# A fused embedding, attention and FFN kernel: where the second LayerNorm's tiles are normalised

## What was changed

GpSimd normalises one tile per step instead of two on every second: the first tile of a pair right after the pair's deviation, the second in the next step behind that step's division. `SHORT_NORM` goes from 12 to 10, so GpSimd normalises tiles 0 to 9. Tiles 10, 11 and 15 are normalised by VectorE, tiles 12, 13 and 14 by ScalarE as `rstd * h1 + shift`, for which GpSimd computes `shift = -mean * rstd`. The transposed tiles 12 and 14 go to PSUM bank 3 and no longer wait for the tile before them. The statistics of tile 15 are read from PSUM, ahead of its copy to SBUF. VectorE's work of the last steps is written out in another order. The idle matmuls ahead of the last transposes go from 5 and 7 (tiles 14, 15) to 2, 2 and 3 (tiles 13, 14, 15), and into bank 2.

```diff
@@ -78,11 +78,13 @@
 ROUNDED_BY_SCALAR = [4, 5]
 SCALAR_OUTPUT = [("shift", 0), ("shift", 1), ("shift", 2), ("round", 4), ("shift", 3), ("round", 5), ("shift", 4), ("shift", 5)]
 
-SHORT_NORM = QTILES - 4
+SHORT_NORM = QTILES - 6
+NORM_BY_SCALAR = (QTILES - 4, QTILES - 3, QTILES - 2)
+LAST = QTILES - 1
 
 WARM_B = (9, 0, 2)
 WARM_D = (2, 4, 2)
-WARM_E = (5, 7)
+WARM_E = (2, 2, 3)
 WARM_F = (13, 16, 1)
 WARM_G = (16, 9, 6)
 
@@ -272,6 +274,7 @@
         mv2 = sb("mv2", [128, QTILES, 2])
         var2 = sb("var2", [128, QTILES])
         rstd2 = sb("rstd2", [128, QTILES])
+        shift2 = sb("shift2", [128, QTILES])
         xln = sb("xln", [128, 4, EMB])
         xt = view(arena_c, 0, [2, TOKENS], HALF)
         xmaxs = sb("xmaxs", [HALF, 2, QTILES])
@@ -340,8 +343,8 @@
         wout_done, std_ready, lnt_taken, g_done, spread_by_scalar = (
             sem(n) for n in ("wout_done", "std_ready", "lnt_taken", "g_done", "spread_by_scalar"))
         p_ready, pt_taken, ot_saved = (sem(n) for n in ("p_ready", "pt_taken", "ot_saved"))
-        h1_by_scalar, xt_saved, cs_sqrt, csrow_saved, w1_by_scalar, x_by_scalar, w1t_saved, gelu_done, hh_by_scalar, yu_by_scalar, h1_shifted = (
-            sem(n) for n in ("h1_by_scalar", "xt_saved", "cs_sqrt", "csrow_saved", "w1_by_scalar", "x_by_scalar", "w1t_saved", "gelu_done", "hh_by_scalar", "yu_by_scalar", "h1_shifted"))
+        xln_by_scalar, h1_by_scalar, xt_saved, cs_sqrt, csrow_saved, w1_by_scalar, x_by_scalar, w1t_saved, gelu_done, hh_by_scalar, yu_by_scalar, h1_shifted = (
+            sem(n) for n in ("xln_by_scalar", "h1_by_scalar", "xt_saved", "cs_sqrt", "csrow_saved", "w1_by_scalar", "x_by_scalar", "w1t_saved", "gelu_done", "hh_by_scalar", "yu_by_scalar", "h1_shifted"))
 
         block = ctx.enter_context(nc.Block())
         made = {}
@@ -389,9 +392,13 @@
         def new_cols(i):
             return slice(TILE * i, min(TILE * (i + 1), TOKENS))
 
+        def norm_steps(i):
+
+            return SHORT_NORM + sum(3 if n in NORM_BY_SCALAR else 2 for n in range(SHORT_NORM, i + 1))
+
         def xt_bank(i):
 
-            return PS[0:HALF, 7, 0:256]
+            return PS[0:HALF, 3 if i >= QTILES - 4 and i % 2 == 0 else 7, 0:256]
 
         def scores_of(i, n):
 
@@ -473,6 +480,11 @@
                 pool.wait_ge(rden_done, i + 1)
                 pool.tensor_tensor(prob[:, i % 3, :, :], prob[:, i % 3, :, :], rden[:, i % 2, :].rearrange("p (n a) -> p n a", a=1).to_broadcast([128, 4, KEYS]), ALU.mult).then_inc(p_divided, 1)
 
+            def normalise_tile(n):
+                if n >= 4:
+                    pool.wait_ge(xt_ready, n - 3)
+                pool.tensor_scalar(xln[:, n % 4, :], h1[:, n, :], mv2[:, n, 0:1], rstd2[:, n:n + 1], ALU.subtract, ALU.mult).then_inc(xln_ready, 1)
+
             def normalise_pair(i):
 
                 a = i - 1
@@ -481,18 +493,18 @@
                 pool.wait_ge(norm_step, i)
                 pool.tensor_tensor(rstd2[:, a:i + 1], var2[:, a:i + 1], minus_half[:, :].to_broadcast([128, 2]), ALU.pow).then_inc(norm_step, 1)
                 pool.wait_ge(norm_step, i + 1)
-                for n in (a, i):
-                    if n >= 4:
-                        pool.wait_ge(xt_ready, n - 3)
-                    pool.tensor_scalar(xln[:, n % 4, :], h1[:, n, :], mv2[:, n, 0:1], rstd2[:, n:n + 1], ALU.subtract, ALU.mult).then_inc(xln_ready, 1)
+                normalise_tile(a)
 
             def deviation(i):
 
-                done = SHORT_NORM + 2 * (i - SHORT_NORM)
+                done = norm_steps(i - 1)
                 pool.wait_ge(stats2_ready, i + 1)
                 pool.tensor_scalar(var2[:, i:i + 1], mv2[:, i, 1:2], 1.0, 1e-5, ALU.mult, ALU.add).then_inc(norm_step, 1)
                 pool.wait_ge(norm_step, done + 1)
                 pool.tensor_tensor(rstd2[:, i:i + 1], var2[:, i:i + 1], minus_half[:, :], ALU.pow).then_inc(norm_step, 1)
+                if i in NORM_BY_SCALAR:
+                    pool.wait_ge(norm_step, done + 2)
+                    pool.tensor_scalar(shift2[:, i:i + 1], mv2[:, i, 0:1], rstd2[:, i:i + 1], -1.0, ALU.mult, ALU.mult).then_inc(norm_step, 1)
 
             for step in range(QTILES + 4):
                 if 1 <= step <= QTILES:
@@ -500,7 +512,9 @@
                 i = step - 4
                 if 0 <= i < SHORT_NORM and i % 2:
                     normalise_pair(i)
-                elif i >= SHORT_NORM:
+                elif i >= 2 and i % 2 == 0 and i <= SHORT_NORM:
+                    normalise_tile(i - 1)
+                if i >= SHORT_NORM:
                     deviation(i)
 
 
@@ -728,11 +742,15 @@
                 if i < SHORT_NORM:
                     pe.wait_ge(xln_ready, i + 1)
                 else:
-                    if i >= QTILES - 2:
-                        keep_clock(3, WARM_E[i - (QTILES - 2)])
-                    pe.wait_ge(xln_by_vector, i - SHORT_NORM + 1)
-                if i >= 1:
-                    pe.wait_ge(xt_saved, 2 * i)
+                    if i >= QTILES - 3:
+                        keep_clock(2, WARM_E[i - (QTILES - 3)])
+                    if i in NORM_BY_SCALAR:
+                        pe.wait_ge(xln_by_scalar, NORM_BY_SCALAR.index(i) + 1)
+                    else:
+                        pe.wait_ge(xln_by_vector, i - SHORT_NORM + 1 if i < NORM_BY_SCALAR[0] else i - SHORT_NORM + 1 - len(NORM_BY_SCALAR))
+                before = i - 1 if i < QTILES - 4 else i - 2
+                if before >= 0:
+                    pe.wait_ge(xt_saved, 2 * (before + 1))
                 for c in range(2):
                     mm = pe.transpose(xt_bank(i)[:, 128 * c:128 * (c + 1)], xln[:, i % 4, HALF * c:HALF * (c + 1)], ident[:, :])
                 mm.then_inc(xt_ready, 1)
@@ -775,7 +793,7 @@
 
 
 
-            keep_clock(3, WARM_F[0])
+            keep_clock(2, WARM_F[0])
             pe.wait_ge(scale_step, 5)
             pe.transpose(PS[0:2, 1, 0:HALF], top[:, :], ident[0:HALF, 0:HALF]).then_inc(ext_ready, 1)
             pe.wait_ge(cs_step, 3)
@@ -922,7 +940,15 @@
             def save_h1(i):
                 if i >= FULL:
                     act.wait_ge(h1_ready, i + 1)
+                    if i == LAST:
+                        act.wait_ge(bn2_step, i + 1)
                     act.activation(h1[:, i, :], h1_bank(), ACT.Copy).then_inc(h1_by_scalar, 1)
+
+            def normalise_by_scalar(i):
+                if i in NORM_BY_SCALAR:
+                    act.wait_ge(norm_step, norm_steps(i))
+                    act.wait_ge(xt_ready, i - 3)
+                    act.activation(xln[:, i % 4, :], h1[:, i, :], ACT.Identity, scale=rstd2[:, i:i + 1], bias=shift2[:, i:i + 1]).then_inc(xln_by_scalar, 1)
 
             def exponentials_01(i):
                 exponentials(i, (0, 1))
@@ -933,7 +959,7 @@
             for step in range(QTILES + 5):
                 if step == QTILES + 4:
                     act.activation(warm[:, 0:1], eps_ln[:, :], ACT.Sqrt)
-                for stage, lag in ((save_h1, 4), (save_o, 3), (exponentials_01, 0), (save_pt, 2), (exponentials_23, 0)):
+                for stage, lag in ((save_h1, 4), (save_o, 3), (exponentials_01, 0), (save_pt, 2), (exponentials_23, 0), (normalise_by_scalar, 5)):
                     if 0 <= step - lag < QTILES:
                         stage(step - lag)
 
@@ -1134,15 +1160,20 @@
 
 
             def stats2(i):
-                wait_h1(dve, i + 1)
-                dve.bn_stats(bn2[:, i, :], h1[:, i, :]).then_inc(bn2_step, 1)
+                if i == LAST:
+                    dve.wait_ge(h1_ready, i + 1)
+                    dve.bn_stats(bn2[:, i, :], h1_bank()).then_inc(bn2_step, 1)
+                else:
+                    wait_h1(dve, i + 1)
+                    dve.bn_stats(bn2[:, i, :], h1[:, i, :]).then_inc(bn2_step, 1)
                 dve.wait_ge(bn2_step, i + 1)
                 dve.bn_aggr(mv2[:, i, :], bn2[:, i, :]).then_inc(stats2_ready, 1)
 
             def normalise2(i):
-                if i >= SHORT_NORM:
-                    dve.wait_ge(norm_step, SHORT_NORM + 2 * (i - SHORT_NORM) + 2)
+                if i >= SHORT_NORM and i not in NORM_BY_SCALAR:
+                    dve.wait_ge(norm_step, norm_steps(i))
                     dve.wait_ge(xt_ready, i - 3)
+                    wait_h1(dve, i + 1)
                     dve.tensor_scalar(xln[:, i % 4, :], h1[:, i, :], mv2[:, i, 0:1], rstd2[:, i:i + 1], ALU.subtract, ALU.mult).then_inc(xln_by_vector, 1)
 
             def save_xt(i):
@@ -1158,10 +1189,21 @@
                         cols = slice(TILE * first, min(TILE * last, TOKENS))
                         dve.tensor_reduce(xmins[:, :, n:n + 1], xt[:, :, cols], AX.X, ALU.min).then_inc(xext_done, 1)
 
-            for step in range(QTILES + 8):
+            for step in range(LAST + 4):
                 for stage, lag in ((bias_and_max, 0), (add_embedding, 4), (denominators, 1), (weight_extras, 1), (stats2, 4), (normalise2, 5), (save_xt, 7), (extrema, 8)):
                     if 0 <= step - lag < QTILES:
```

(11 more changed lines are left out.)

## What the kernel has to compute

```python
h = concat([tok(x, Wp, bp), txt(x_txt, ...)], axis=1)      # (16, 126, 192)
h = h + attn(layernorm(h), ...)                             # 5x5 neighbourhood attention, 4 heads of 24
h = h + ffn(layernorm(h), w1, b1, w2, b2)                   # 8-bit fake-quantised FFN, 768 wide

def layernorm(x, eps=1e-5):
    return (x - mean(x)) / sqrt(var(x) + eps)               # over the channels

def ffn(x, w1, b1, w2, b2):
    cs = power of two near sqrt(max|x|) / sqrt(max|w1|)     # per channel, over all tokens
    h = gelu(fake_quant(x / cs) @ fake_quant(w1 * cs).T + b1)
    return fake_quant(fake_quant(h) @ fake_quant(w2).T + b2)
```

## Where the time went without the edit

| | before |
|---|---|
| time, median of 3 runs | 160.37 us (160.32 to 160.39) |
| the profiled execution's own time | 161.12 us |
| its span in the trace | 159.3 us |
| TensorE matmuls (PE) busy | 129.8 us (81%) |
| VectorE (DVE) busy | 120.2 us (75%) |
| ScalarE (ACT) busy | 91.5 us (57%) |
| GpSimd (POOL) busy | 67.6 us (42%) |
| mean granted TensorE clock | 0.942 |
| chain that ended last, by engine | PE 34%, DVE 28%, POOL 19% |

### Its profile

One profiled execution on the slowest core, in us unless ns is written; L12 is line 12 of the kernel. 1 busy time (PEld: TensorE's weight loads), 2 busy tenths in 40 slices (PEclk: granted clock), 3 DMA queues, 4 the chain that ended last, 5 costly groups with the idle time before them and its releaser, 6 DMA issues.

```text
span 159.3 us, 3615 instructions
## 1 busy us (share of the span) xinstructions
PE 129.8 (81%) x1252; PEld 95.9 (60%) x1252; DVE 120.2 (75%) x453; ACT 91.5 (57%) x250; POOL 67.6 (42%) x108
## 2 busy tenths in 40 slices
PE   7879996899998997999999668995998887876100
PEld 7669972357866664667766448894342775775000
DVE  3039899884969985577887486887689979966793
ACT  3002312863659996578999561408699838910190
POOL 5002661200005469848999951079500027881000
PEclk9999999999999998589999999998799999999955
DMA  5899990000000000000000000000000000000037
GB/s 166 263 363 359 249 297 7 0 0 0 4 0 2 4 2 4 0 4 2 4 4 4 0 0 4 2 0 0 0 0 0 4 0 0 0 4 0 0 124 265
DMA packets 4469, 8.54 MB, mean 54 GB/s; under 512 B 507, under 2 KB 2651, under 8 KB 4452
## 3 DMA queue, kind: packets, MB, share of 16 engines
q1 hardware_dynamic: 4308, 7.73, 15.3%
q10 hardware_dynamic: 144, 0.59, 1.0%
HBM read 6.77 MB, written 1.55 MB: 52 GB/s over the span
## 4 chain that ended last, share of the span: by engine, by line
PE 34%; DVE 28%; POOL 19%; issue 5%; ACT 5%; DMA 5%; DVEq 1%; SPq 1%; POOLq 0%; ACTq 0%
DVE hmaxs L1250 8%; POOL arena_b L474 6%; PE PS L600 5%; POOL xln L487 5%; DMA arena_a<-in_patches 5%; PE PS L722 4%; POOL arena_g L543 3%; PE PS L692 3%; PE PS L586 3%; PE PS L745 3%; PE PS L685 3%; PE PS L680 2%; POOL arena_b L546 2%; PE PS L750 2%; POOL rstd L482 2%
## 5 line engine op out<-in xcount | busy, mean ns | idle before, releaser
L474 POOL TENSOR_TENSOR arena_b<-arena_b,rden 128x512 f32<-128x512 f32 x16 | 16.6, 1042 | 26.3 <-DVE rden L1118 26.2
L586 PE MATMUL PS<-ones 128*128 128x128 f32 x184 | 25.4, 294 | 1.7 <-POOL spread L432 1.1
L907 ACT ACTIVATE arena_b<-arena_a,negmax 128x128 f32<-128x128 f32 x64 | 25.0, 396 | 1.2 <-DVE negmax L1106 1.2
L586 PEld LDWEIGHTS PS<-ones 128*128 128x128 f32 x184 | 23.3, 205 | 2.8 <-POOL spread L432 1.1
L1106 DVE CUSTOM_DVE_ANT_0 arena_a<-PS,arena_g 128x128 f32<-128x128 f32 x64 | 14.8, 286 | 7.4 <-PE PS L722 6.8
L600 PE MATMUL PS<-wp_sb,arena_a 128*128 128x192 f32 (+1 forms) x84 | 15.1, 330 | 1.8 <-DMA arena_a<-in_patches 1.1
L1250 DVE TENSOR_REDUCE hmaxs<-arena_a 128x1 f32<-128x1024 f32 (+3 forms) x14 | 13.7, 1045 | 1.8 <-ACT arena_a L962 1.8
L962 ACT ACTIVATE arena_a<-PS,w_sb,gscale 128x1024 f32<-128x1024 f32 (+3 forms) x14 | 13.8, 1091 | 1.5 <-PE PS L812 1.4
L600 PEld LDWEIGHTS PS<-wp_sb,arena_a 128*128 128x128 f32 (+1 forms) x84 | 12.6, 176 | 3.3 <-DMA arena_a<-in_patches 1.4
L871 ACT ACTIVATE std<-mv,eps_ln 128x1 f32<-128x1 f32 (+2 forms) x8 | 2.4, 295 | 20.5 <-DVE mv L990 20.5
L745 PE MATMUL PS<-ident,arena_b 128*128 128x128 f32 x64 | 10.9, 296 | 3.3 <-POOL arena_b L474 3.3
(11 more groups left out here) (225 smaller groups left out, 280.6 us busy)
## 6 DMA issues: line engine op xcount, KB each, us to landing
arena_a<-in_patches SPq DMA_DIRECT2D x6, 384.0 KB, 8.2
out<-arena_c SPq DMA_DIRECT2D x4, 288.0 KB, 2.2
w_sb<-in_w SPq DMA_DIRECT2D x1, 579.0 KB, 16.4
wp_sb<-in_wp ACTq DMA_DIRECT2D x1, 576.0 KB, 4.8
arena_f<-in_w SPq DMA_DIRECT2D x1, 576.0 KB, 12.4
arena_f<-in_w1t SPq DMA_DIRECT2D x1, 576.0 KB, 14.2
hid_sb<-in_hid SPq DMA_DIRECT2D x1, 545.5 KB, 9.3
arena_b<-in_ids SPq DMA_DIRECT2D x1, 385.0 KB, 10.7
```

What stands on the lines that cost most here:

```text
L474: pool.tensor_tensor(prob[:, i % 3, :, :], prob[:, i % 3, :, :], rden[:, i % 2, :].rearrange("p (n a) -> p n a", a=1).to_broadcast([128, 4 ...
L586: pe.matmul(PS[:, bank, 0:128], ones[:, :], ones[:, :], start=True, stop=True)
L907: act.activation(prob[:, i % 3, n, :], biased[:, i % 2, n, :], ACT.Exp, bias=negmax[:, i % 2, n:n + 1], scale=-1.0, accum_out=sums[:, i % ...
```

## A guess before measuring

The prediction took the kernel as bound by how nearly tied GpSimd, ScalarE and TensorE interleave. Savings of 2.5 (clock), 1.2 (norms off GpSimd) and 1.4 us (tail) summed to 5.1 us, giving 155.3 us, between 153.8 and 158.3 us.

## Measured

New time over old: 0.9714, so faster.

| | before | after |
|---|---|---|
| time, median of 4 runs each | 160.38 us (160.32 to 162.87) | 155.77 us (155.29 to 156.10) |
| ratio, 95% interval | | 0.9714 (0.9647 to 0.9780) |
| the profiled execution's own time | 161.12 us | 156.07 us |
| its span in the trace | 159.3 us | 154.2 us |
| mean granted clock | 0.942 | 0.947 |

The kernel became 4.6 us faster by the medians, and the two profiled spans differ by 5.1 us.

A forecast was written before the change was run, and what follows sets the result against it.

The forecast's parts named there:

- The late division and the wait: Tile 5's division, behind a 2.01 us burst of two norms, starts about 1.0 us earlier; most of TensorE's 1.18 us wait goes.
- The clock, 2.5 us: After that wait, to 68 to 69 us, the granted clock is at half; it then stays up, counted as 2.5 us.
- Little comes from smoothing: Later in the kernel ScalarE is busy 3.99 us of 4, so spreading the norms gains little there.
- Two norms off GpSimd, 1.2 us: Ahead of the last division two norms (2.01 us) leave GpSimd; two more separate deviations give about 0.8 us back: 1.2 us.
- The tail, 1.4 us: Behind the last division, filler passes go from twenty-four to fourteen, with two banks and statistics from PSUM: 1.4 us saved.
- The way to a slower kernel: Fewer fillers halve the clock in the tail, costing 4 us while the early slow stretch stays: about 161.5 us; slower 0.06.

## Looking back

### Why the prediction came out right in its sum, and where a step of it was wrong

The prediction was 155.3 us, and 155.77 us was measured. Its sum was 2.5 us for the clock, 1.2 us for norms taken off GpSimd and 1.4 us for the tail, 5.1 us in all; the traces differ by 5.1 us and the medians by 4.6. One term (the norms taken off GpSimd) was counted for a cause that does not act beside the spreading, and a cause set aside had a like size, so that the sum came out as it did is partly luck.

**The main cause.** The larger and surer part of the gain is not the spreading of the norms but the rest of the change: two norms fewer on GpSimd, so that no pair stands right ahead of the last division, and a shorter tail behind it. With the bursts put back into the kernel after, so that only this rest stayed, the kernel took 158.17 us at the median and 155.78 at the lowest, 2.4 us under the kernel before by both. The traces place it, as worked out below: 0.94 us ahead of the last division and 1.26 us behind it. The norms spread alone, with the rest as before, gave 1.2 us at the median and 0.7 at the lowest time (ratio 0.9919, interval 0.9845 to 0.9994). Spread on top of the rest they moved the median by another 1.6 to 2.4 us (155.77 and 156.57 us in two sets of the kernel after), but the lowest time by only 0.25 to 0.5 us, and the intervals of the ratios to the kernel before overlap (0.9717 to 0.9841 with bursts, 0.9647 to 0.9780 and 0.9746 to 0.9887 without), so this part is not clear of noise. The two profiled executions look otherwise, with 4.0 of their 5.1 us ahead of the last division, because one long fall of the clock in the profile before makes up 2.4 of these.

**The late division and the wait: right.** The prediction said that the division of tile 5 stood behind a burst of 2.01 us and would come 1.0 us earlier. It came at 60.15 us instead of 61.14, and the wait went from 1.18 to 0.18 us.

**The clock, 2.5 us: right for the profiled execution.** With idle matmuls put into that wait and the bursts kept, the granted clock stayed at 1.00 (2.4 GHz) where it had been at 0.50 (1.2 GHz), and the stretch from the first to the last division went from 41.45 to 39.09 us: 2.36 us. That the wait matters is borne out by all profiles: in the three where the wait of 1.17 to 1.18 us stood open the clock fell behind it (for 7, 3.5 and 3.5 us), in the five without it the clock stayed up there. The Trainium skill, in TensorE: Matmul & The Clock Gate, section What's actually happening, says that the default state is throttled and that activity releases it; that the idle matmuls kept the clock up agrees. But the median of that kernel was 160.51 us against 160.55. The prediction took what one execution lost for what every execution gives back. With the fall lasting 3.5 us instead of 7, the same stretch took 39.90 us, so the price was 0.8 us and not 2.4; that other executions of the kernel before have no early fall at all is inferred from their times only.

**"Little comes from smoothing" later: wrong.** The prediction put this aside because ScalarE was busy 3.99 us of 4. With the clock up and all twelve norms on GpSimd in both, bursts took 39.09 us from the first to the last division and single norms 37.39: 1.70 us. Two terms make it up. Once the norms had begun, GpSimd was idle 0.65 us ahead of one division with bursts, and never with single norms. And a last pair of norms stood ahead of the last division as a whole; spread out, the second one (1.01 us) stands behind it. That second term is no gain by itself: with the norms only spread, the deviations of the last tiles came later and the tail took 11.47 us instead of 10.49, so 0.7 of the 1.7 us were left at the minima. A busy ScalarE did not show that it set the pace: GpSimd's order of work did.

**Two norms off GpSimd, 1.2 us: wrong as a term beside the spreading.** With tiles 10 and 11 back on GpSimd, spread out, the last division started at 86.14 us against 86.21, and the lowest time was 155.43 us against 155.29 and 155.53 in the two sets of the kernel after. To the minima the two kernels differ by 0.2 us (their tails took 9.51 and, with the clock up, 9.23 us). The term was true only in the presence of bursts: with the clock falling at 62 to 63 us in both, the first to the last division took 39.90 us with all twelve norms on GpSimd in pairs and 38.96 with ten, 0.94 less. The spreading had already moved one of the two behind the last division, and what was left went at VectorE. Timeline of the kernel after, both engines:

```profile
83.87 1.04 POOL L481 TENSOR_TENSOR arena_b<-arena_b,rden 128x512 f32<-128x512 f32 x1
83.94 1.09 DVE L1177 TENSOR_SCALAR xln<-arena_f,mv,rstd 128x192 f32<-128x192 f32 x1 [1.21 <-POOL rstd L504]
...
85.97 0.16 DVE L1144 RECIPROCAL rden<-sums 128x4 f32<-128x4 f32 x1
86.21 1.04 POOL L481 TENSOR_TENSOR arena_b<-arena_b,rden 128x512 f32<-128x512 f32 x1 [0.37 <-DVE rden L1144]
86.52 0.84 DVE L1177 TENSOR_SCALAR xln<-arena_f,mv,rstd 128x192 f32<-128x192 f32 x1
...
93.73 0.37 DVE L1177 TENSOR_SCALAR xln<-arena_f,mv,rstd 128x192 f32<-128x192 f32 x1
```

Beside a division the same norm takes 1.09 and 0.84 us on VectorE, alone 0.37. VectorE's reciprocal for the last division stands behind the first of them, and GpSimd waits 0.37 us for it. The path comes out even.

**The tail, 1.4 us: right in size, hidden in the profile.** The profiled execution shows only 0.41 us. With the clock up in the tail, the second execution of the kernel after and the one with the bursts back both take 9.23 us from the last division to the minima, against 10.49 before: 1.26 us. Fewer fillers alone gave 0.70 of it (and 0.62 at the lowest time, while the median stayed at 160.50 us against 160.54); the other 0.56, for the second bank, the norms on ScalarE and the new order of VectorE's work, was not taken apart. In the profiled execution a fall of the clock took 0.85 us back.

**The way to a slower kernel.** The prediction feared that fewer fillers would let the clock fall in the tail, at 4 us, and put that at about 161.5 us; its own terms give 161.8 (157.8 and 4). The clock fell in the tail in one of the two profiles of the kernel after, behind an idle time at 84 to 86 us where neither kernel has fillers, and cost 0.85 us.

**Further down: not forecast.** Of the 5.1 us between the spans, 0.75 come after the minima. Of these 0.43 us lie where the clock's later fall met other work: in the profile before it lay over the transposes and the first matmuls of the hidden layer (0.79 granted from 108 to 116 us), after it mostly over idle matmuls. This is chance more than change: the other five kernels, in whose profiles it lay over the first hidden matmuls, spent 29.2 to 29.6 us between minima and hidden maxima, the kernels before and after 27.2 to 27.7.

**What adds up and what stays open.** Without a fall ahead of the minima, the traces give 1.64 us ahead of the last division and 1.26 us behind it, 2.9 us. The lowest times differ by 2.7 to 2.9 us (158.17 and 158.27 against 155.29 and 155.53), but this agreement proves little: those of the kernel before go with a mean granted clock of 0.966 and those of the kernel after with 0.976 and 0.973, and the one run of the kernel before at 0.976 took 159.01 us. The rest of the difference between the medians, 1.1 to 1.7 us, would be falls of the clock that come less often or meet less work; no profile of a run at 158.2 us was taken, so this last part is inferred and not shown. Open too is why times at the higher mean clock can be longer: the kernel with the filled wait took 158.91 and 159.03 us at 0.977 and 0.976, like that one run of the kernel before, and never less.

### What to carry to other kernels

When one engine serves a loop that the others wait for, look at what stands in its queue ahead of the work they need, and not at its busy share: one 1.0 us instruction instead of two in a row brought the last division 1.7 us nearer here, with the same work. Then look at what the moved instruction now stands ahead of: 1.0 of the 1.7 us was lost again behind the last division. Two gains that come from the same wait are not added: price the second one with the first already made, as the norms moved off GpSimd were worth 0.9 us beside bursts and next to nothing beside single norms. Before a slow stretch of the clock is taken as the price of a wait, look at several executions: one profile shows a fall that others do not have.

### What the runs showed of the hardware

The same idle time of TensorE is followed by a fall of the granted clock in one execution and not in another: 1.2 us of waiting at 61 us was followed by the lower level from 62 us on in the profile before (and in the two other profiles with that wait), a like wait of 1.22 us at 90 us of the same profile was not, and with the instructions unchanged the fall at 87 us was in one profile of the kernel after and not in the other. The length differs too: in the profile before it lasted until 69 us, and with fewer fillers, which act only 30 us later, the same fall was over by 66 us. The Trainium skill, in TensorE: Matmul & The Clock Gate, section What's actually happening, calls the number of slow matmuls at a kernel's start run-variable. These traces show the same of falls in the middle of a kernel.

A `tensor_scalar` of 128x192 fp32 on VectorE that starts 0.07 us behind a division on GpSimd ends 0.12 us after that division (85.03 against 84.91 us), and the one that starts 0.31 us behind the next ends 0.11 us after it (87.36 against 87.25). The Trainium skill, in SBUF — State Buffer, section Who interferes with whom, says of a VectorE instruction in a 2-port mode, which a `tensor_scalar` can enter, and the port pair that VectorE and GpSimd share: "Whoever issues first gets the shared pair for the whole instruction; the other **fully blocks** (not throttle)". The two ends agree; whether the instruction ran in such a mode no run here shows. The same norm took 0.37 us on VectorE while GpSimd was idle, 0.54 to 0.55 us on ScalarE, whether GpSimd and VectorE worked beside it or not, and 1.00 to 1.01 us on GpSimd.
